# Placing expert pairs batch by batch in a transformer stack with top-2 routing

**Trace summary.** How to read it: one execution, slowest core, us unless ns; L and a number is a source line. 1 busy time by engine, 2 the same in 40 slices (tenths; PEclk the granted TensorE clock), 3 DMA queues, 4 the chain that set the end, 5 groups by cost and what they waited for, 6 DMA issues and landing times.

```text
span 802.3 us, 12575 instructions
## 1 busy us (share of the span) xinstructions
PE 605.6 (75%) x4396; PEld 394.9 (49%) x4396; DVE 490.9 (61%) x1292; ACT 315.7 (39%) x478; POOL 212.8 (27%) x216
## 2 busy tenths in 40 slices
PE   1488789998888617889094998378989989998754
PEld 0233455565545316668083885024555555555534
DVE  6678776677665414475121436387786777766994
ACT  1111566654446304335031452013555555575321
POOL 5410010100111431100725033630302210234764
PEclk9995999998989758899586999655999999999986
DMA  6615785554001110011121122120121211000000
GB/s 222 176 45 145 165 210 118 133 101 82 22 23 42 46 47 27 24 34 48 52 59 54 47 77 68 34 72 21 43 73 32 82 23 43 24 22 1 14 13 27
DMA packets 47629, 51.90 MB, mean 65 GB/s; under 512 B 6255, under 2 KB 40417, under 8 KB 47537
## 3 DMA queue, kind: packets, MB, share of 16 engines
q1 hardware_dynamic: 45521, 46.91, 23.2%
q0 software_dynamic: 2048, 4.20, 1.8%
HBM read 33.56 MB, written 19.60 MB: 66 GB/s over the span
## 4 chain that ended last, share of the span: by engine, by line
PE 26%; DVE 14%; issue 4%; POOL 4%; another core or an unknown queue 2%; ACT 1%; DMA 1%; POOLq 0%; DVEq 0%; ACTq 0%
PE ps L554 4%; PE ps L509 3%; PE ps L533 3%; DVE mx L735 3%; PE ps L1133 3%; PE ps L580 2%; PE ps L1123 1%; PE ps L512 1%; DVE xn L1031 1%; POOL pairs_scratch L1322 1%; POOL on_all L1334 1%; PE ps L1374 1%; POOL vraw L1334 1%; DVE qs L861 1%
## 5 line engine op out<-in xcount | busy, mean ns | idle before, releaser
L735 DVE TENSOR_REDUCE mx<-ps 128x1 f32<-128x384 f32 (+3 forms) x352 | 214.5, 636 | 79.0 <-PE ps L512 73.4
L629 ACT ACTIVATE pT<-ps 128x1024 f32<-128x1024 f32 x160 | 162.1, 1022 | 88.7 <-PE ps L537 72.8
L512 PE MATMUL ps<-mask_qk,identb 128*128 128x128 bf16 (+2 forms) x352 | 95.0, 270 | 0.0
L509 PE MATMUL ps<-stA 96*128 96x128 bf16 (+3 forms) x256 | 71.8, 342 | 23.1 <-DVE mx L735 18.2
L509 PE MATMUL ps<-kA,stA 96*128 96x128 bf16 (+3 forms) x256 | 69.9, 330 | 20.7 <-DVE mx L735 17.2
L554 PE MATMUL ps<-pT,vA 128*32 128x512 f32 (+3 forms) x1024 | 82.2, 458 | 0.7 <-ACT pT L629 0.7
L1198 DVE CAST x_hi<-ps 128x128 fp32r<-128x128 f32 x46 | 13.3, 289 | 83.3 <-PE ps L1102 67.2
L554 PEld LDWEIGHTS ps<-pT,vA 128*32 128x32 f32 x1024 | 41.7, 114 | 34.5 <-issue 24.9
L1160 ACT ACTIVATE pT<-ps 128x512 f32<-128x512 f32 x46 | 27.3, 596 | 76.1 <-PE ps L1117 72.2
L1133 PE MATMUL ps<-w_sb,pT 128*128 x368 | 52.7, 290 | 5.7 <-ACT pT L1170 3.5
L1133 PEld LDWEIGHTS ps<-w_sb,pT 128*128 128x128 f32 x368 | 48.4, 205 | 7.1 <-issue 7.1
(11 more groups left out here) (277 smaller groups left out, 1145.7 us busy)
## 6 DMA issues: line engine op xcount, KB each, us to landing
stA<-stack_scratch SPq DMA_DIRECT2D x48, 192.0 KB, 3.3
stB<-stack_scratch SPq DMA_DIRECT2D x48, 192.0 KB, 4.5
stack_scratch<-part SPq DMA_DIRECT2D x12, 384.0 KB, 2.8
stack_scratch<-part SPq DMA_DIRECT2D x12, 256.0 KB, 3.0
pT<-pairs_scratch SPq DMA_DIRECT2D x46, 64.0 KB, 1.9
outs_scratch<-pT SPq DMA_DIRECT2D x46, 64.0 KB
w_lo<-w_scratch SPq DMA_DIRECT2D x8, 256.0 KB, 5.3
w_sb<-in_L_ffn_W_dram SPq DMA_DIRECT2D x8, 256.0 KB, 5.7
```

Source lines behind the costliest of these rows:

```text
L509: pe.matmul(ps[:, bank, m * w:(m + 1) * w], stA[:, 0, h, qb * P:w], kk[:, 0:w], start=(m == 0), stop=False)
L512: pe.matmul(diagonal, identb[:], mask_qk[:].unsqueeze(1).broadcast_to([P, len(heads), P]), start=False, stop=True).then_inc(a["sc"], 1)
L629: act.activation(dst_, src, ACT.Exp, scale=SCALE).then_inc(a["ex"], 1)
L735: nc.vector.tensor_reduce(mx[:, g % 2, qb, heads[0]:heads[0] + nh], ps[:, S_BANK[n % 2], 0:nh * w].rearrange("p (h k) -> p h k", h=nh), AX ...
```

**Old kernel.**

| | before |
|---|---|
| time, median of 3 runs | 803.29 us (803.24 to 803.97) |
| the profiled execution's own time | 804.87 us |
| its span in the profile | 802.3 us |
| granted TensorE clock, mean | 0.882 of full speed |
| TensorE matmul busy | 605.6 us, 75% |
| VectorE busy | 490.9 us, 61% |
| ScalarE busy | 315.7 us, 39% |
| GpSimd busy | 212.8 us, 27% |

**Reference program.**

```python
x = x + _L0_attn_ref(_layernorm(x), Wqkv, Wout)
# experts, on the normalised x
top_v, top_i = jax.lax.top_k(routing_logits, 2)      # of E = 8 experts
top_w = jax.nn.softmax(top_v, axis=-1)
h = jax.nn.gelu(jnp.einsum('bnd,edf->bnef', x, W1) + b1, approximate=False)   # F = 512
y = jnp.einsum('bnef,efd->bned', h, W2) + b2
out = jnp.einsum('bne,bned->bnd', comb, y)           # only the two chosen experts count
```

**Change tried.** Pairs are ranked and scattered for each batch, not for each half: the second batch of a half continues the counts of the first, and pairs that don't fit in the first batch's tiles go to further tiles behind them. The scratch in DRAM becomes one per half, so that the second half's scatter no longer waits for the first half's reads. A `SCAT` or `GATH` step is now one indirect DMA, and `network_order` merges these steps among others. `REG` reads one register, ahead of its tile's `XTT`. `COMB` waits for its batch's eight gathers. Normalised rows of batches 0 and 1 are kept in the place of two experts' second matrices, which are loaded later (`LOADX`).

```diff
 def routing_order(b):
-    o = [(n, b, 0, 0) for names in ROUTING for n in names]
-    if b % 2:
-        o += [(n, b // 2, 0, 0) for n in ("CNT", "RANK", "POS", "SCAT")]
-    return o
+    return [(n, b, 0, 0) for names in ROUTING for n in names] + [(n, b, 0, 0) for n in ("CNT", "RANK", "POS")]
+
+def pairs(name, b):
+    return [(name, b, n, 0) for n in range(2 * NB)]
...
-                o += [("REG", hf, 0, 0)] + [("XG", hf * NTL + n, 0, 0) for n in range(XG)]
+                o += [("XG", hf * NTL + n, 0, 0) for n in range(XG)]
         if k + 2 < last:
-            o.append(("XTT", k + 2, 0, 0))
+            o += [("REG", k + 2, 0, 0), ("XTT", k + 2, 0, 0)]
...
-            if k - 1 == (hf + 1) * NTL - 1:
-                o.append(("GATH", hf, 0, 0))
...
-    start = 3 * len(steps0[B - 1]) // 8
-    o += of("A0", steps0[B - 1][:start]) + merged(of("A0", steps0[B - 1][start:]), of("M", routing_order(0)))
-    start = len(steps0[B]) // 8
+    o += merged(of("A0", steps0[B - 1]), of("M", routing_order(0)))
     weights = [("SETUP", "WS", e, 0, 0) for e in range(E)]
-    o += of("A0", steps0[B][:start]) + merged(of("A0", steps0[B][start:]), merged(of("M", routing_order(1)), weights))
-    o += of("A0", steps0[B + 1]) + setup("LOADF")
+    half_way = len(steps0[B]) // 2
+    o += merged(merged(of("A0", steps0[B][:half_way]), of("M", routing_order(1))), merged(weights, of("M", pairs("SCAT", 0))))
+    o += merged(of("A0", steps0[B][half_way:] + steps0[B + 1]), of("M", pairs("SCAT", 1)))
+    o += setup("LOADX", "LOADF")
...
-    o += merged(flat(rounds[:12]), of("M", routing_order(2) + routing_order(3)))
+    o += merged(flat(rounds[:4]), of("M", routing_order(2)))
+    o += merged(flat(rounds[4:12]), merged(of("M", routing_order(3)), of("M", pairs("SCAT", 2))))
     weights = [("SETUP", n, c, 0, 0) for c in range(3) for n in ("QW", "QV", "TW")]
-    o += merged(flat(rounds[12:NTL + 2]), weights)
-    at = NTL + 2
-    o += flat(rounds[at:at + 4])
-    for t in range(TH):
-        o += rounds[at + 4 + t] + of("M", [("COMB", 0, t, 0)])
-        if t == 3:
-            o += of("A1", first1[:2])
-    at += 4 + TH
-    o += merged(flat(rounds[at:]), of("A1", first1[2:]))
-    start = steps1[0].index(("LN", 2, 0, 0))
-    o += of("A1", steps1[0][:start]) + of("M", [("COMB", 1, t, 0) for t in range(NB)]) + of("A1", steps1[0][start:])
-    o += of("M", [("COMB", 1, t, 0) for t in range(NB, TH)])
-    for s in range(1, B - 1):
+    at = NTL + 3
+    o += merged(flat(rounds[12:at]), merged(of("M", pairs("SCAT", 3)), weights))
+    o += merged(flat(rounds[at:at + 4]), of("M", pairs("GATH", 0)))
+    turn = first1.index(("LN", 1, 0, 0))
+    o += rounds[at + 4] + of("M", [("COMB", 0, t, 0) for t in range(NB)])
+    at += 5
+    for n in range(2 * NB):
+        o += rounds[at + n] + of("A1", first1[:turn][2 * n:2 * n + 2]) + of("M", [("GATH", 1, n, 0)])
+    at += 2 * NB
+    o += flat(rounds[at:at + 2])
+    early = steps1[0].index(("S", 0, 1, 0))
+    late = [("LN", 2, 0, 0), ("NORM", 2, 0, 0)]
+    s0 = [step for step in steps1[0] if step not in late]
+    o += of("M", [("COMB", 1, t, 0) for t in range(NB)]) + of("A1", first1[turn:])
+    o += merged(flat(rounds[at + 2:]), of("A1", s0[:early]))
+    o += of("A1", s0[early:early + 2]) + of("M", pairs("GATH", 2)) + of("A1", s0[early + 2:])
+    o += of("M", [("COMB", 2, t, 0) for t in range(NB)]) + of("A1", late) + of("M", pairs("GATH", 3))
+    at = steps1[1].index(("LN", 3, 0, 0))
+    o += of("A1", steps1[1][:at]) + of("M", [("COMB", 3, t, 0) for t in range(NB)]) + of("A1", steps1[1][at:])
+    for s in range(2, B - 1):
...
-        xs_d = nc.dram_tensor("pairs_scratch", [NTL * P, D], F32).ap()
+        xs_d = [nc.dram_tensor(f"pairs_scratch{hf}", [NTL * P, D], F32).ap() for hf in range(HALVES)]
...
+            elif name == "LOADX":
+                sp.wait_ge(ld_e, 32)
+                sp.wait_ge(scat, 16 * 2 * TH)
+                sp.wait_ge(N["xt"], B + 2)
+                for e in range(E - 2, E):
+                    sp.dma_start(w2_sb[:, e], w2[e].rearrange("(c p) n -> p c n", p=P)).then_inc(ld_e, 16)
...
             elif name == "REG":
-                pe.wait_ge(M["pos"], b + 1)
-                for k in range(NTL):
-                    tiles[b * NTL + k] = pe.value_load(tid_i[0:1, b, k:k + 1], min_val=0, max_val=(E - 1) * F)
+                hf, k = n // NTL, n % NTL
+                if k == 0:
+                    pe.wait_ge(M["pos"], 2 * hf + 2)
+                tiles[n] = pe.value_load(tid_i[0:1, hf, k:k + 1])
...
+        def place_vector(dve, b):
...
+            if not second:
+                link(v, v.tensor_copy(count, more))
+                tiles_of(full)
+                before(base, full)
+                link(v, v.tensor_tensor(ends[:, 0:E], base, full, ALU.add))
+                link(v, v.scalar_tensor_tensor(rank[:], tokens(base), float(P), rank[:], ALU.mult, ALU.add))
+            else:
+                link(v, v.tensor_tensor(rank[:], rank[:], tokens(count), ALU.add))
+                link(v, v.tensor_tensor(count, count, more, ALU.add))
+                link(v, v.tensor_scalar(step, full, float(P), None, ALU.mult))
+                link(v, v.tensor_tensor(past[:], rank[:], tokens(step), ALU.is_ge))
+                tiles_of(more)
+                link(v, v.tensor_tensor(more, more, full, ALU.subtract))
+                before(end, more)
...
             elif name == "SCAT":
-                pool.wait_ge(M["pos"], b + 1)
-                pool.wait_ge(ld_fill, 32)
-                if b:
-                    pool.wait_ge(M["xtt"], b * NTL)
-                for t in range(TH):
-                    for k in range(2):
-                        g_.indirect_dma_start(xs_d, ..., xe[:, t, :], None).then_inc(scat, 16)
+                    if e == 0:
+                        pool.wait_ge(M["pos"], b + 1)
+                        pool.wait_ge(ld_fill, 16 * (1 + HALVES))
+                    g_.indirect_dma_start(xs_d[hf], at, xe[hf][:, row, :], None).then_inc(scat, 16)
```

More of the change, by code:

```diff
@@ L156, in experts_order @@
             o.append(("XG", n, 0, 0))
-        for hf in range(HALVES):
-            if k - 1 == (hf + 1) * NTL - 1:
-                o.append(("GATH", hf, 0, 0))
         rounds.append(o)
@@ L355, in network @@
         row32 = sb("row32", [P, 1])
-        rank = sb("rank", [P, TH, E])
-        e8 = sb("e8", [P, 4, E])
+        rank = sb("rank", [P, NB, E])
+        past = sb("past", [P, NB, E])
+        e8 = sb("e8", [P, 8, E])
         e88 = sb("e88", [P, E, E])
-        te = sb("te", [P, NTL, E])
+        te = sb("te", [P, NTL, 2 * E])
         tid = sb("tid", [P, NTL])
-        pos = sb("pos", [P, 2, TH])
-        pos_i = sb("pos_i", [P, HALVES, 2, TH], I32)
+        pos = sb("pos", [P, 2, NB])
+        pos_i = sb("pos_i", [P, B, 2, NB], I32)
         tid_i = sb("tid_i", [P, HALVES, NTL], I32)
@@ L814, in setup_sync @@
                 sp.wait_ge(cleared, 3)
-                sp.dma_start(xs_d.rearrange("(p n) d -> p n d", p=P // 2),
-                             stB[0:P // 2, 0, 0:1, 0:2 * D].bitcast(F32).broadcast_to([P // 2, 2 * NTL, D])).then_inc(ld_fill, 16)
                 sp.dma_start(stB[MR:MR + 3, 1], fill[:].unsqueeze(1).broadcast_to([3, 2 * HG, T])).then_inc(ld_fill, 16)
+            elif name == "FILL":
+                sp.wait_ge(cleared, 4)
+                sp.wait_ge(ld_fill, 16)
+                for hf in range(HALVES):
+                    sp.dma_start(xs_d[hf].rearrange("(p n) d -> p n d", p=P // 2),
+                                 b1r[P // 2:P, 0:D].bitcast(F32).unsqueeze(1).broadcast_to([P // 2, 2 * NTL, D])).then_inc(ld_fill, 16)
             elif name == "LOADE":
@@ L905, in setup_vector @@
                 dve.wait_ge(made, MADE)
+                dve.wait_ge(cleared, 3)
+                link(v, v.tensor_scalar(row32i[:], row32i[:], 31, None, ALU.bitwise_and))
+                link(v, v.tensor_copy(row32[:], row32i[:]))
                 for r, raw in ((b1r, on_all[:, 0, :]), (b2r, on_all[:, 1, 0:D])):
@@ L1085, in experts_tensor @@
                 take(M["rkd"], b + 1)
[L1086 to L1090, removed]
+                ahead = misc[:, 0:NB * E].rearrange("p (t e) -> p t e", e=E)
+                pe.matmul(misc[:, 0:NB * E], earlier[:], counted[:].rearrange("p t e -> p (t e)"), start=True, stop=False)
+                for d in range(1, NB):
+                    pe.matmul(ahead[:, d:NB, :], onesb[:], counted[:, 0:NB - d, :], start=False, stop=(d == NB - 1))
+                pe.matmul(misc[:, NB * E:2 * NB * E], onesb[:], counted[:].rearrange("p t e -> p (t e)"),
                           start=True, stop=True).then_inc(M["rank"], 1)
             elif name == "REG":
-                pe.wait_ge(M["pos"], b + 1)
-                for k in range(NTL):
-                    tiles[b * NTL + k] = pe.value_load(tid_i[0:1, b, k:k + 1], min_val=0, max_val=(E - 1) * F)
+                hf, k = n // NTL, n % NTL
+                if k == 0:
```

(110 more changed lines are left out.)

46 lines of the change are left out of this document (19 added, 27 removed).

**Effect.** Change in run time: +0.44%.

The changed kernel takes 806.80 us (median of 35 runs), against 803.21 us for the kernel before (35 runs). The ratio is 1.0044, with a 95% interval of 1.003 to 1.0057: it is slower by 0.4%. The profiled execution took 803.4 us with a span of 801.7 us, so it lies 3.4 us under its kernel's median, while that of the kernel before lies 1.7 us above its own. The two traces show where the stages moved, but by their own times the changed kernel is 1.5 us faster, where by the medians it is 3.6 us slower: differences of a few microseconds between two traces can come from the execution alone.

A forecast was written before the change was run, and what follows sets the result against it. TensorE was taken to set the expert stage's pace, with waits around it; 46 us of gains less 27 us of added work left 19 us gained, giving 784 us, range 766 to 802 us.

The forecast's parts named there:

- the cost of registers in the tile loop: In the tile loop, 46 register reads take 30 us of TensorE's sequencer at 0.66 us each, 12 us of them exposed.
- Starting the first tile 10 us earlier: Before the first tile, one register is read instead of 23 and a batch's scatter is half as long: some 10 us gained.
- the denser routing: In the first attention, denser routing and scatters cost perhaps 5 us.
- Taking 20 of the 22 us between the halves: Between the halves, the second scatter goes to its own scratch beneath the first half's tiles: about 20 us gained.
- 8 us from each gather: At the two gathers in the expert stage, gathering by batch gives about 8 us in each place.
- Ten us for ranking, beside the tiles: On VectorE's ordered list, beside the tiles, ranking runs four times with a longer second pass: about 10 us added.
- The other side: In the tile loop, lone reads cost 1.5 us exposed per tile, 69 us, ending about 815 us; chance of slower 0.12.

The follow-up runs named there:

- the spaced run: The changed kernel with register bounds given again and the last batch's eight scatters each waiting for one more tile's turn: 787.01 us, ratio 0.9809 to the kernel before.

**Why the prediction was wrong.**

**Main cause.** The forecast was 784 us, and 806.8 us were measured, 0.4% slower than before. What turned a gain into a loss is register arithmetic that the forecast had not counted: with the two bounds of the register read given again, and nothing else changed, the kernel took 791.1 us, ratio 0.982 to the kernel before, so the lost bounds cost 16 to 18 us. The same loss of bounds put into the kernel before made it slower by 5.8 us, and moved the pace of its tiles from 2.45 to 2.94 us.

**The step that failed: the cost of registers in the tile loop.** The forecast priced the 46 register reads that move into the loop at 0.66 us each and took 12 us of them as exposed. It looked at the read and not at what the read feeds, which it put at nothing. With bounds and reads in each tile, the pace was 2.47 us, so the reads cost the steady part nothing. Without bounds, 18 register instructions stood among a tile's products where 6 had stood, and TensorE, which had no idle time there, took 3.0 to 3.4 us for a tile. The diff showed that `min_val` and `max_val` went; it was read as a move of the read.

**The rest of the sum was off as well.** The 791.1 us with the bounds given again lie inside the forecast range of 766 to 802 us, but in part by luck. The 12 us set aside for the reads were not spent, and without them the sum says 772 us. So of the 23 us between forecast and measurement, the arithmetic explains 16 less those 12; the other 19 us are in the other terms. The trace with the bounds given again shows where. Its execution was 4 us slower than its kernel's median, and of the 22 us by which it misses these terms, 16 lie ahead of the first tile, 5 in the stages with the gathers, and 2 in tiles 0 to 22 and the gap between the halves.

**Starting the first tile 10 us earlier.** The mechanism was right: the 15.10 us of reads ahead of the first tile went. Putting all reads back ahead of each half, with bounds, cost 19.6 us (810.7 for 791.1 us), as both blocks of reads lay bare with 14.20 and 13.69 us. But the first tile came at 303.5 us, not sooner than the 300.3 us before, since the first attention ended later: 13.6 us in these two traces, and 11 to 28 us over all traces of the two orders. The forecast had 5 us for the denser routing there. That term was too small. In every trace of the new order TensorE waited 6.5 and 8.4 us for VectorE's routing steps within the attention. Yet undoing the order gained nothing in the total: with routing placed as before and the scatters behind the attention, the attention ended 6.1 us sooner, the first tile waited 3.92 us for its rows, and the kernel took 806.9 us.

**Taking 20 of the 22 us between the halves.** The trace shows 18.1 us, so as a reading of that gap it was right. But a scratch for each half does not give this by itself: with a scratch for each half and nothing else changed, the kernel before took 810.4 us, 5.9 us more, for two reasons. First, 13.67 us of register reads had stood beneath the wait and came to light. Second, the scatter was taken as free beneath the tiles, and it isn't: sixteen indirect DMAs in a row held tiles 13 to 22 for 16.7 us. The changed kernel avoids the first by reading tile by tile, and has rows of eight, one of which made a step between two tiles 8.33 us long (with the bounds given again).

**8 us from each gather.** At the first the forecast was right for the place: the two steps between tiles that hold it took 20.6 us before, which is 15.6 us over the pace of 2.45 us (the forecast read about 19), and 12.7 us with the bounds given again. But the same stage also took up steps of the second attention, so its tiles 23 to 45 took 2.9 us more than before with the bounds (9.2 us without), and the way from the last turn to the end 14.3 us less (11.9 us without). Over both stages that is 11.4 us gained with the bounds, where the two gathers were to give 16, and 2.7 us in the changed kernel. What each gather has of it isn't separated.

**Ten us for ranking, beside the tiles.** This wasn't measured by itself. With the bounds given again tiles 0 to 22 still take 11.2 us more than before (88.8 for 77.7 us), and spacing out one batch's scatter takes 6.4 us of that from tiles 13 to 22, which then take 23.9 us, for 23.8 us before. The rest, some 5 us, lies in tiles 0 to 13, where ranking and the other scatter now stand. A rival was not tested: the granted TensorE clock over tiles 0 to 22 was 0.83 of full speed in the trace with the bounds and 0.86 in the spaced one, against 0.90 before. How the 5 us divide stays open.

**The other side.** The strongest rival was that a read costs more alone than in a row, up to 1.5 us in each tile, for about 815 us. It came out on the right side, but by a mechanism that the runs refute: the 1.5 us were assumed, and with a read in each tile and its bounds the pace was 2.47 us, for 2.45 us before. The reads were not what cost.

**What to carry to other kernels.**

Give a register that forms an address its lowest and highest value, and compare the list of instructions around the matmuls before and after a change of it: in this loop with no idle time, 12 more register instructions cost a tile 0.5 to 0.9 us (2.94 us, and 3.1 to 3.4 us, for 2.45 us). When a wait is taken away, look what stood beneath it, since that comes to light next: here 14 us of reads. Before the medians of two kernels are explained by two traces, compare a stage in which nothing was changed: here the end of the first attention lay up to 9 us apart in traces of the same order. Ask of work that is moved beneath a full loop whether it holds up that loop's waits: here sixteen scatters in a row cost tiles 13 to 22 16.7 us. The merged order didn't space out GpSimd, which had nothing to wait for (the last batch's eight scatters started 1.2 to 1.4 us apart), and a wait on the loop's own progress did (2.4 to 2.9 us apart), which took the step between two tiles from 8.33 to 2.78 us.

**What the runs showed of the hardware.**

- Other compute engines started late beside rows of indirect DMAs on GpSimd. The DMAs took 0.94 to 0.97 us for the most part, with 0.30 us to the next. In the run of the kernel before with a scratch for each half, ScalarE waited 5.11 and 8.21 us and VectorE 10.77 us with the releaser "remote" while sixteen were sent or just behind them; in the spaced run, with one indirect DMA to a tile, 2.4 to 2.9 us apart, no such wait was left at that place. Beside the gathers in a row it happened too: with the bounds given again VectorE waited 7.99 us this way at the first gather. Why the others' waits end late isn't known from these runs.
- TensorE's register reads were slow beside such a row as well: in that same run, 23 reads with bounds left TensorE idle for 19.98 us while sixteen scatters ran beside them, and for 13.67 us later on, with no scatter beside them. It wasn't so each time: in the kernel before, 23 reads beside a row took 15.3 us.
- The last scatter of the kernel before is a GpSimd instruction of 0.96 us from 398.51 us, and in the chain of waits its data stand for 2.24 us from the same start.
- 23 register reads with bounds in a row took TensorE 14.9 to 15.3 us in four of six places, with a median of 0.64 us from one to the next, and 16.8 and 21.8 us in two places where a row of indirect DMAs ran beside them (from the first read's start to the last one's end). Without bounds they took 8.8 and 8.9 us, with a median of 0.36 us from one to the next. With one read in each tile, with bounds, the steady pace was 2.47 us, for 2.45 us with the reads ahead of each half.
- With the tile's register read without bounds, the traces had seven SEQ_ASSERT a tile at the products where they had one at the read with bounds (322 for 46 in all), and 18 register instructions among a tile's products for 6.
